# Attention scores of the second query tile: two score products in a row, then one mask product for both heads

## What was changed

In a unit of the second query tile, the mask product followed each of the two score products. Now both score products come first, and one mask product writes the last 128 columns of both heads' 256 columns, by an output view of two blocks and a mask view that repeats the tile. Only the first score product opens the bank with `start`. Units of the first query tile are as before.

```diff
                 for j, r in enumerate(heads):
                     ins = pe.matmul(out[:, j * nk:(j + 1) * nk], q_stack[b.parity][0:96, place(g, r), qt * P:(qt + 1) * P],
-                                    k_stack[b.parity][0:96, place(g, r), 0:nk], start=not masked, stop=masked and j == nh - 1)
-                    if not masked:
-                        ins = pe.matmul(out[:, (j + 1) * nk - P:(j + 1) * nk], ident_b[:], mask_b[:], start=False, stop=True)
+                                    k_stack[b.parity][0:96, place(g, r), 0:nk], start=not masked and j == 0, stop=masked and j == nh - 1)
+                if not masked:
+                    ins = pe.matmul(view(out[:], nk - P, [[nk, nh], [1, P]]), ident_b[:], view(mask_b[:], 0, [[0, nh], [1, P]]),
+                                    start=False, stop=True)
                 ins.then_inc(scores_done, 1)
```

## The program it belongs to

```python
x = x + attn(layernorm(x))          # then the convolution and the experts

def attn(x):                        # H = 16 heads, HD = 32
    q, k, v = heads(x @ Wqkv.T + bqkv)
    q, k = rope(q), rope(k)
    att = einsum('bhqd,bhkd->bhqk', q, k) / sqrt(HD)
    att = where(causal, att, -inf)  # query t sees the keys 0..t
    y = einsum('bhqk,bhkd->bhqd', softmax(att), v)
    return merge(y) @ Wo.T + bo
```

## Where the time went without the edit

| what | value |
|---|---|
| time before, median of 3 runs | 2603.62 us (2599.36 to 2605.42) |
| the profiled execution's own time | 2603.65 us |
| its span in the trace | 2602.0 us |
| TensorE (PE) busy in the span | 2503.8 us, 96% |
| VectorE (DVE) busy | 1130.7 us, 43% |
| ScalarE (ACT) busy | 1134.4 us, 44% |
| GpSimd (POOL) busy | 726.3 us, 28% |
| first and last mask product of the second query tile | 60.0 and 733.4 us |

### Its profile

One profiled execution on the slowest core, in us unless ns is written; L12 is line 12 of the kernel. 1 busy time (PEld: TensorE's weight loads), 2 busy tenths in 40 slices (PEclk: granted clock), 3 DMA queues, 4 the chain that ended last, 5 costly groups with the idle time before them and its releaser, 6 DMA issues.

```text
span 2602.0 us, 42737 instructions
## 1 busy us (share of the span) xinstructions
PE 2503.8 (96%) x14856; PEld 2127.0 (82%) x14856; DVE 1130.7 (43%) x1977; ACT 1134.4 (44%) x2836; POOL 726.3 (28%) x675
## 2 busy tenths in 40 slices
PE   6999999999969999997999999999999999999998
PEld 6788888888758999986888888888888888888887
DVE  5666666666549899884212211221222112211221
ACT  3676766666756667664322222222222222222222
POOL 3435353535328788870000000000830000000000
PEclk8999999999979999997999999999999999999999
DMA  6676667676624555545401110111321101100100
GB/s 145 98 119 101 118 97 121 95 122 94 108 72 146 161 170 173 167 148 170 162 8 65 65 48 17 65 65 45 102 96 65 34 32 65 65 31 34 65 17 17
DMA packets 129940, 233.65 MB, mean 90 GB/s; under 512 B 12312, under 2 KB 20792, under 8 KB 129824
## 3 DMA queue, kind: packets, MB, share of 16 engines
q1 hardware_dynamic: 125104, 223.12, 35.9%
q0 software_dynamic: 2560, 8.39, 1.0%
q10 hardware_dynamic: 2160, 0.53, 0.1%
HBM read 131.18 MB, written 50.50 MB: 70 GB/s over the span
## 4 chain that ended last, share of the span: by engine, by line
PE 54%; DVE 0%; DMA 0%; SPq 0%; issue 0%; ACT 0%; DVEq 0%
PE moe_bank L760 18%; PE moe_bank L761 18%; PE moe_bank L762 18%; DMA w_stage<-in_w 0%; DVE w_lo L1389 0%; SPq L1260 0%; DVE x_rows L1420 0%; SPq L1248 0%; ACT w_hi L1319 0%; DVE tile_sum L1352 0%; PE moe_bank L1432 0%; SPq L1256 0%; DVE logit_sums L1349 0%; DVE numbers L1346 0%; DVE chosen L1358 0%
## 5 line engine op out<-in xcount | busy, mean ns | idle before, releaser
L1403 DVE TENSOR_TENSOR h_lo<-hid,h_hi 128x512 fp32r<-128x512 f32 x256 | 182.8, 714 | 1075.4 <-ACT h_hi L1337 1075.4
L1333 ACT ACTIVATE hid<-moe_bank,b_cols 128x512 f32<-128x512 f32 x256 | 176.6, 690 | 1021.5 <-PE moe_bank L762 1021.4
L760 PE MATMUL moe_bank<-z_hi,w_hi 128*128 128x512 f32 x1024 | 399.7, 390 | 2.9 <-DVE w_lo L1389 2.9
L761 PE MATMUL moe_bank<-z_lo,w_hi 128*128 128x512 f32 x1024 | 399.4, 390 | 0.0
L762 PE MATMUL moe_bank<-z_hi,w_lo 128*128 128x512 f32 x1024 | 399.3, 390 | 0.0
L760 PE MATMUL moe_bank<-w_hi,h_hi 128*128 128x512 f32 x1024 | 398.3, 389 | 0.0
L761 PE MATMUL moe_bank<-w_lo,h_hi 128*128 128x512 f32 x1024 | 398.3, 389 | 0.0
L762 PE MATMUL moe_bank<-w_hi,h_lo 128*128 128x512 f32 x1024 | 398.3, 389 | 0.0
L760 PEld LDWEIGHTS moe_bank<-z_hi,w_hi 128*128 128x128 f32 x1024 | 192.9, 188 | 43.1 <-issue 3.0
L761 PEld LDWEIGHTS moe_bank<-z_lo,w_hi 128*128 128x128 f32 x1024 | 193.1, 189 | 40.1
L762 PEld LDWEIGHTS moe_bank<-z_hi,w_lo 128*128 128x128 f32 x1024 | 192.8, 188 | 40.0
(11 more groups left out here) (180 smaller groups left out, 4735.2 us busy)
## 6 DMA issues: line engine op xcount, KB each, us to landing
q_stack<-r_hi SPq DMA_DIRECT2D x64, 256.0 KB, 5.6
k_stack<-r_hi SPq DMA_DIRECT2D x64, 256.0 KB, 7.5
z_hi<-zT_d SPq DMA_DIRECT2D x16, 1024.0 KB, 7.7
z_lo<-zT_d SPq DMA_DIRECT2D x16, 1024.0 KB, 9.8
x_rows<-x_d SPq DMA_DIRECT2D x16, 1024.0 KB, 8.6
x_in<-in_x SPq DMA_DIRECT2D x16, 512.0 KB, 3.8
q_stack<-r_lo SPq DMA_DIRECT2D x32, 256.0 KB, 7.0
k_stack<-r_lo SPq DMA_DIRECT2D x32, 256.0 KB, 8.7
```

Source lines behind the costliest of these rows:

```text
L760: pe.matmul(out, lhs[0], rhs[0], start=first, stop=False)
L761: pe.matmul(out, lhs[0], rhs[1], start=False, stop=False)
L1333: act.activation(hid[:, j % 2, :], h_bank[j % 4][:], ACT.Gelu_apprx_tanh, bias=b1_cols[:, e, j:j + 1]).then_inc(h_bank_free, 1)
L1403: dve.tensor_tensor(h_lo[:, j % 2, :], hid[:, j % 2, :], h_hi[:, j % 2, :].bitcast(F32), ALU.subtract).then_inc(h_low, 1)
```

## Timing with the edit

The kernel needs nearly the same time, 0.29% less.

| | before | after |
|---|---|---|
| median of 10 runs | 2604.98 us (2599.36 to 2607.34) | 2596.63 us (2594.39 to 2600.40) |
| ratio, 95% interval | | 0.9971 (0.9961 to 0.9981) |
| profiled execution, its span | 2603.65, 2602.0 us | 2596.04, 2594.3 us |
| last mask product of the second query tile starts at | 733.4 us | 725.9 us |

The change makes the kernel faster by 0.29%, by the ratio 7.6 us of 2604.98 (4.9 to 10.2 by the interval). The trace shows the gain inside attention: the last of these mask products starts 7.5 us earlier.

A forecast was written before the change was run, and what follows sets the result against it. The prediction took TensorE to bound attention: 0.09 to 0.14 us saved in each of 128 units, 12 to 18 us, less some loss at the stage's ends, so 12 us. It forecast 2592 us, between 2583 and 2603 us.

The forecast's parts named there:

- TensorE sets the pace: Mid-attention: TensorE busy for a whole 200 us at full clock, so savings there go straight into the time if softmax keeps up.
- From score to score 0.12 us, then 0.21 us to the mask: Changed unit of the second query tile: 0.12 us between score starts, then again 0.21 us from second score to mask.
- the unit's 0.45 us: Second query tile: first score to transposes, 0.45 us with mask columns paid in full, 0.40 us if hiding a weight load.
- the bound where its columns are paid: Wide mask to transposes: 0.07 us plus about 0.05 us for 128 more columns, giving a unit of 0.45 us.
- The way to slower: Wide mask waits for the score just issued: some 0.07 us per unit or 9 us, ending at 2612 us; slower had 0.06.
- The main rival: The 0.21 us belong to the score itself: unit stays about 0.54 us, time 2603 us; within 0.2% had 0.28.
- this term of the sum: Saving per unit of the second query tile: 0.09 to 0.14 us, over 128 units 12 to 18 us.
- the ends of the stage: Ends of the attention stage, where TensorE waits for other engines: some of the 12 to 18 us lost, leaving 12 us.

The follow-up runs named there:

- the order alone: Against the kernel before: both scores of a unit first, then two mask products of 128 columns instead of one wide mask; 2595.97 us, ratio 0.9965.
- the low part first: Against the changed kernel: VectorE's low part of the next sequence's normalised input moved ahead of the last step's row maxima; 2592.47 us, ratio to before 0.9958.

## Review

### Why the prediction was right in sum and wrong in its parts

The forecast was 12 us less, 2592 us, with 2583 to 2603 us as the range; the kernel took 2596.63 us against 2604.98 us, 7.6 us less by the ratio of the runs. The main cause is the order of the products on TensorE, which closes a hole between the first mask and the second score: with the two score products side by side, and the mask still in two narrow products, the kernel took 2595.97 us (ratio 0.9965, 0.9953 to 0.9978; the whole change 0.9971, 0.9961 to 0.9981), and 0.070 of the 0.078 us that a unit saves came from that alone.

**TensorE sets the pace: right.** It was busy for 200.00 of 200 us in mid-attention before and for 199.42 us after, at full clock, and each step of a sequence that holds a changed unit became shorter, by 0.07 to 0.11 us (medians).

**From score to score 0.12 us, then 0.21 us to the mask: wrong, and this is the step that failed.** The prediction took the 0.22 us behind the first score for the price of going from a score to a mask, so it expected it once more behind the second score. It was 0.223 us from score to score and 0.123 us from score to mask. The two errors, 0.10 us too little and 0.09 us too much, nearly cancel: it was luck that the unit's 0.45 us came out near the measured 0.466 us. What follows the first score does not matter: 0.227 us to a mask, 0.223 us to another score. The extra 0.1 us lies ahead of that score's own data, as two things show. Halving the weight columns of both scores took the 0.223 us to 0.169 us. And in the first two units of the changed kernel, where a projection runs ahead of the scores instead of the products with the values (32 weight columns each), it is gone. This is one of them. The timeline of TensorE, after:

```profile
60.00 0.39 PE L552 MATMUL attn_bank<-wT_hi,xT_lo 128*128 128x512 f32 x1
60.23 0.40 PE L575 MATMUL attn_bank<-k_stack,q_stack 96*128 96x256 f32 x2
60.47 0.28 PE L578 MATMUL attn_bank<-mask_b,ident_b 128*128 128x256 bf16 x1
```

Two scores take 0.24 us to the mask here, and 0.34 us (412.22 to 412.56) behind products with the values. The change does not touch this cost.

**What the change really removes** is a hole between the first mask and the second score. Before, that mask and the second score took 0.040 + 0.205 = 0.245 us. Side by side, a score takes 0.123 us; where two narrow masks follow each other, the first takes 0.068 us to the second, and the second 0.056 us to the transposes. That leaves some 0.06 us. The hole is time in which other columns can run: with the first mask made 256 columns wide, in the old order, the stretch took 0.247 us, so the added 128 columns were free, while behind the second score the same columns cost 0.053 us. Neither the number of instructions nor a price for going between bf16 and fp32 that comes on top of the columns fits that. The likeliest owner is the second score's weight load, which the trace records from the start of the mask product on. These are the weight loads on TensorE in the unit of the kernel before:

```profile
409.75 0.19 PEld L575 LDWEIGHTS attn_bank<-k_stack,q_stack 96*128 96x128 f32 x1 [0.20 <-issue]
409.98 0.10 PEld L578 LDWEIGHTS attn_bank<-mask_b,ident_b 128*128 128x128 bf16 x1
409.98 0.20 PEld L575 LDWEIGHTS attn_bank<-k_stack,q_stack 96*128 96x128 f32 x1
410.23 0.10 PEld L578 LDWEIGHTS attn_bank<-mask_b,ident_b 128*128 128x128 bf16 x1
```

The score's load starts with the mask's product, at 409.98 us, and its record is twice as long as that of the bf16 mask. That it is the load was not shown by itself: halving the second score's weights in the old order made the stretch 0.281 us, because the narrower products had costs of their own. Nor does every fp32 load stick out behind a narrow mask: the first transpose loses only 0.006 us there (0.115 against 0.109 us).

The size fits a load. The score products of the first query tile have weights of the same shape, but 128 instead of 256 columns of data. They start 0.112 us apart (median), hardly less than the 0.120 us of projections with 256 columns, so something other than the data seems to set these 0.112 us. If it is the weight load, an estimate from these starts is that 0.112 - 0.056 = 0.056 us of it stick out behind a narrow mask, where the hole is some 0.06 us.

The Trainium skill, page "TensorE: Matmul & The Clock Gate", section "LDWEIGHTS (loading the stationary operand)", puts a weight load at its columns divided by 1.2, in ns. For 128 columns that is an estimate of 107 ns; against the 56 ns of a narrow mask some 50 ns would stick out, and the measured hole of about 60 ns is near that. The profile's record of that load is longer, 0.20 us, but records of 0.19 us stand between projections that start 0.12 us apart, so a record is not the time that a load adds. The same page, section "Weight-path perf modes — Fast Weight Load (FWL) and DoubleRow", says that 128 weights of a type other than FP32 load by a faster path. The records of 0.10 us for bf16 and 0.19 to 0.20 us for fp32 agree with that.

**The wide mask: the bound where its columns are paid held.** From the mask to the transposes it took 0.121 us, 0.053 us more than behind a narrow mask. They hide hardly any weight load there: the first transpose got 0.006 us shorter.

**The way to slower, that the wide mask waits for the score just issued, did not show.** From the second score to the wide mask it took 0.123 us, as long as to a narrow mask in the same place.

**The main rival, that the 0.21 us belong to the score itself, so that nothing is gained,** was right of the first score, in 0.1 us of its 0.227 us, and wrong of the second. The unit became 0.072 us shorter to its transposes (0.538 to 0.466 us, medians), not 0.09 to 0.14 us: this term of the sum was set too high, 12 to 18 us where it was 128 x 0.078 = 10.0 us (0.078 us with what the first transpose gains).

**The loss was of the foreseen kind, but not at the ends of the stage.** Of the 10.0 us, 7.5 us arrived at the last mask. A sequence goes through TensorE in twelve steps, one for each unit. About 1.9 us went to the first steps of 13 of the 16 sequences (the third to the fifteenth), which became longer, most of them by about 0.1 us: the projection of the values waits there for VectorE, which makes the low part of the normalised input (the projections take their inputs as a high and a low part), and VectorE's time does not follow TensorE's. Another 0.4 us went to the first steps of the first and the last sequence; the cause there is not shown. With the instruction that makes the low part moved ahead of the row maxima, the wait was almost gone (0.38 instead of 0.70 us from the transposes to the projection), the first step fell from 4.57 to 4.30 us (medians), and the kernel took 2592.47 us, though its interval (0.9942 to 0.9973) overlaps that of the change.

In one place, while the pipeline fills, TensorE got a lower clock after the change, and a step of the first sequence took 1.3 us longer. The window of 85 to 90 us before (engines, then clock, DMA share, GB/s):

```profile
85.00:90.00 5.00, 4.45 (x41) 4.03 (x42) 2.31 (x6) 2.18 (x10) 2.19 (x10) 1.00 0.77 117
```

The same window after:

```profile
85.00:90.00 5.00, 4.63 (x27) 4.66 (x28) 2.24 (x6) 2.28 (x9) 2.19 (x10) 0.66 0.80 120
```

The granted clock was 1.00 before and 0.66 after, and 27 products ran instead of 41. Part of the stretch was at the 1.2 GHz level. In both traces TensorE had stood idle for about 1.8 us just ahead of it. The kernels with the order alone and with the low part first show 0.66 too. The drop does not follow the order of the products: behind the same idle stretch the clock was 0.50 in two kernels with the old order as well (from 90 to 92 us with both masks made wide, behind 1.74 us idle; from 88 to 90 us with half the weights for the second score, behind 1.58 us), and it stayed at 1.00 with the scores side by side and half the weights for both, behind 1.67 us. What decides it stays open.

The drop cost the change little. The first step of the second sequence, three steps later, became 1.0 us shorter, because TensorE had waited there for other engines before the change, so only some 0.3 us were lost in all. The projection of the values in that step, before, with the low part that it waits for in brackets:

```profile
96.05 0.47 PE L550 MATMUL attn_bank<-wT_hi,xT_hi 128*128 128x512 f32 x1 [0.47 <-DVE xT_lo L498]
```

The same projection after:

```profile
96.15 0.47 PE L550 MATMUL attn_bank<-wT_hi,xT_hi 128*128 128x512 f32 x1
```

### What to carry to other kernels

In a stream of short matmuls, count what stands ahead of each of them and not only columns and instructions: a narrow product between two wide ones can leave a hole, and putting the wide ones side by side got that time back here with the same instructions. A test for such a hole is to widen the narrow product: here 128 more columns behind the first score cost 0.003 us, and 0.053 us behind the second. A saving on the engine that sets the pace is paid out only up to the next wait: look for the product whose operand another engine finishes last, and try to move that engine's instruction ahead.

### What the runs showed that was not expected

- Products with fewer weight columns were slower, not faster. With 64 instead of 128 weight columns in both scores and the mask, the second score took 0.210 us to the wide mask instead of 0.123 us, the wide mask 0.228 us to the transposes instead of 0.121 us, and the first transpose 0.165 instead of 0.109 us, although half of the weights were loaded. A change of the number of weight columns between neighbours is not enough to explain it, as the two scores and the mask all had 64. The cause is not shown.
- Halving the data of an fp32 product saved little: projections of 256 columns start 0.120 us apart, scores of 128 columns 0.112 us and transposes of 128 columns 0.109 us. A bf16 mask of 128 columns took 0.056 us behind another mask.
